# Late graph layers over pairs of batches: other slots for message passing, attention tiles and products, and the inverse root as exp of a logarithm

**Profiler page.** How to read it: one execution, slowest core, us unless ns; L and a number is a source line. 1 busy time by engine, 2 the same in 40 slices (tenths; PEclk the granted TensorE clock), 3 DMA queues, 4 the chain that set the end, 5 groups by cost and what they waited for, 6 DMA issues and landing times. The chain is left out here.

```text
span 2713.5 us, 37626 instructions
## 1 busy us (share of the span) xinstructions
PE 2582.7 (95%) x13467; PEld 1328.9 (49%) x13467; DVE 2099.2 (77%) x3220; ACT 1731.6 (64%) x3103; POOL 1411.3 (52%) x382
## 2 busy tenths in 40 slices
PE   7999999999999999999999999998999898997876
PEld 4554555455455545545555455555443444444544
DVE  7898898898888988988989889885744356357347
ACT  5777777777777777777777777775011343443666
POOL 6776777677777767767767777664410000000000
PEclk9999999999999999999999999999999999999898
DMA  4000000000000000000000000001000000000000
GB/s 110 13 9 13 9 9 13 9 9 13 9 9 13 9 13 9 9 13 13 9 13 12 9 13 10 12 5 28 1 0 1 0 1 5 4 1 4 5 8 9
DMA packets 106638, 30.49 MB, mean 11 GB/s; under 512 B 96151, under 2 KB 97239, under 8 KB 106455
## 3 DMA queue, kind: packets, MB, share of 16 engines
q1 hardware_dynamic: 106454, 28.08, 5.0%
HBM read 25.70 MB, written 2.36 MB: 10 GB/s over the span
## 5 line engine op out<-in xcount | busy, mean ns | idle before, releaser
L591 POOL TENSOR_SCALAR st_floor_l<-st_tiles 128x1024 bf16<-128x1024 f32 x288 | 1305.6, 4533 | 523.1 <-DVE st_tiles L409 523.1
L504 ACT ACTIVATE st_weights_t<-st_turn 128x512 f32<-128x512 f32 x1152 | 625.0, 599 | 423.6 <-PE st_turn L318 423.5
L409 DVE TENSOR_TENSOR st_tiles<-st_S,graph 128x1024 f32<-128x1024 f32 x576 | 703.4, 1221 | 165.0 <-PE st_S L309 163.0
L497 ACT ACTIVATE st_tiles<-st_tiles,st_neg_max 128x1024 f32<-128x1024 f32 x576 | 666.2, 1157 | 10.7 <-DVE st_neg_max L422 10.4
L318 PEld LDWEIGHTS st_turn<-ident,st_tiles 128*128 128x128 f32 x4608 | 492.9, 141 | 257.9 <-issue 129.6
L318 PE MATMUL st_turn<-ident,st_tiles 128*128 128x128 f32 x4608 | 579.2, 278 | 5.7 <-ACT st_tiles L497 4.6
L309 PE MATMUL st_S<-st_x_t,st_q 64*128 64x512 f32 x2048 | 510.1, 615 | 1.9 <-ACT st_q L510 1.2
L332 PE MATMUL st_mix<-st_weights_t,x_cur 128*64 128x512 f32 x2048 | 495.9, 605 | 0.0
L422 DVE CUSTOM_DVE_ANT_0 st_tiles<-st_tiles,st_floor_e 128x1024 f32<-128x1024 f32 x288 | 352.6, 1224 | 7.6
L422 DVE CUSTOM_DVE_ANT_0 st_tiles<-st_tiles,st_floor_l 128x1024 f32<-128x1024 f32 x288 | 351.1, 1219 | 0.0
L1095 DVE SCALAR_TENSOR_TENSOR x_cur<-la_wide,la_emb,x_cur 128x128 f32<-128x128 f32 x512 | 178.9, 351 | 172.4 <-PE la_wide L863 156.3
(11 more groups left out here) (167 smaller groups left out, 2169.5 us busy)
## 6 DMA issues: line engine op xcount, KB each, us to landing
st_scale<-st_scratch SPq DMA_DIRECT2D x128, 128.0 KB, 3.2
graph<-in_adj SPq DMA_DIRECT2D x8, 512.0 KB, 8.4
x_cur<-in_x SPq DMA_DIRECT2D x8, 256.0 KB, 4.7
out<-x_cur SPq DMA_DIRECT2D x8, 256.0 KB, 2.6
la_w<-in_L_gnn_weight SPq DMA_DIRECT2D x6, 256.0 KB, 4.4
st_scratch<-st_row_inv SPq DMA_DIRECT2D x64, 4.0 KB
st_head_w<-in_L_gnn_Wh SPq DMA_DIRECT2D x2, 256.0 KB, 3.8
st_out_w<-in_L_gnn_W_out SPq DMA_DIRECT2D x1, 256.0 KB, 11.2
```

The costliest lines, as they stand in the source:

```text
L409: dve.tensor_tensor(tiles[:, t % RING, :], S[:, slot, :], k["graph"][:, i, :], ALU.mult).then_inc(taken[slot], 1)
L497: act.activation(tiles[:, t % RING, :], tiles[:, t % RING, :], ACT.Exp, bias=neg_max[:, u % 4, i:i + 1], scale=-1.0, accum_out=row_sum[:, ...
L504: act.activation(weights_t[:, u % 2, g * TPH:(g + 1) * TPH, at(0, i, P)], bank.rearrange("p (t n) -> p t n", t=TPH), ACT.Copy).then_inc(fr ...
L591: pool.tensor_scalar(floor_l[:, p % 2, :], tiles[:, late(p) % RING, :], 0.0, NEG_HEADS, ALU.is_equal, ALU.mult).then_inc(floor_l_in, 1)
```

**Old kernel.**

- time, median of 3: 2717.05 us (2715.38 to 2717.62)
- profiled execution: its time, its span: 2715.27 us, 2713.5 us
- busy, whole span: TensorE 2582.7 us (95%), VectorE 2099.2 (77%), ScalarE 1731.6 (64%), GpSimd 1411.3 (52%)
- granted TensorE clock, mean: 0.981
- period 1, 1970 to 2122 us: 152 us, TensorE busy 140.12
- period 2, 2122 to 2317 us: 195 us, TensorE busy 175.97
- period 3, 2317 to 2508 us: 191 us, TensorE busy 171.59
- period 4, 2508 to 2640 us: 132 us, TensorE busy 110.25
- period 5, 2640 us to the end: 74 us, TensorE busy 42.78

**Computes.**

```
x = layernorm(x + L0(x, adj))  # 8-head masked dot-product attention, then an output attention
x = layernorm(x + L1(x, adj))  # Chebyshev orders 1, A, 2AA-1; a weight per node (16 parts)
x = layernorm(x + L2(x, adj))  # 3 rounds: effects = A v; h = relu([v, effects] W1' + b1); v = h W2' + b2
x = layernorm(x + L3(x, adj))  # additive attention: softmax(mask(leaky(src + dst))) h, then elu

def layernorm(x, eps=1e-5):
    return (x - mean(x)) / sqrt(var(x) + eps)      # over the 64 channels
```

**Patch.** Message passing takes five slots a round in place of four: one half of `effects`, a slot without a step, the other half, `hidden`, `news`. Tiles begin at slot 7 of a period, not 5, and the preparation of attention (turn, values, scores) at slot 2, not 0. On TensorE the products of a slot come ahead of mixing and turning back, and on VectorE `take_back` comes behind `accumulate`. On ScalarE `square` and `root` come behind the copies out of PSUM for preparation, message passing and Chebyshev. The inverse root, before Sqrt on ScalarE and a reciprocal on VectorE, becomes Ln and Exp on ScalarE, with one table set loaded ahead.

```diff
-    PRODUCTS, PASSING, TILES_FROM = 6, 6, 5
+    PRODUCTS, PASSING, TILES_FROM, PREPARE = 6, 6, 7, 2
+    def passing_part(s):
+        r, i = divmod(s - PASSING, 5)
+        return (r, ("effects", None, "effects", "hidden", "news")[i], i // 2) if 0 <= r < STEPS else (None, None, None)
-    norm_from.update({SLOTS * (p + 1) + PASSING + 4 * STEPS - 1: (2, p) for p in range(PAIRS)})
-    norm_from.update({SLOTS * (U // 2 + 2) + TILES_FROM + 10 + U % 2 * NT: (3, U) for U in range(B)})
+    norm_from.update({SLOTS * (p + 1) + PASSING + 5 * STEPS - 1: (2, p) for p in range(PAIRS)})
+    norm_from.update({SLOTS * (U // 2 + 2) + TILES_FROM + (18 if U % 2 else 9): (3, U) for U in range(B)})
...
# TensorE, in a slot
-                if prepared is not None and s == 0:
-                    turn_edge_x(prepared)
-                if prepared is not None and s == 1:
-                    edge_values(prepared)
-                if prepared is not None and s == 2:
-                    edge_scores(prepared)
                 if e is not None and 0 <= j < TILES:
                     turn_tile(TILES * e + j)
+                if prepared is not None and s == PREPARE:
+                    turn_edge_x(prepared)
+                if prepared is not None and s == PREPARE + 1:
+                    edge_values(prepared)
+                if prepared is not None and s == PREPARE + 2:
+                    edge_scores(prepared)
...
+                if c is not None and s >= PRODUCTS:
+                    products(c, s - PRODUCTS)
                 if e is not None and 2 <= j <= TILES and j % 2 == 0:
                     mixing(QUARTERS * e + j // 2 - 1)
                 if e is not None and 3 <= j <= TILES + 1 and j % 2 == 1:
                     back(QUARTERS * e + j // 2 - 1)
-                if c is not None and s >= PRODUCTS:
-                    products(c, s - PRODUCTS)
...
# VectorE
                 dve.wait_ge(rooted, i + 1)
-                dve.reciprocal(root, root).then_inc(inverted, 1)
-                dve.wait_ge(inverted, i + 1)
                 dve.tensor_tensor(X, X, rows_of(root), ALU.mult).then_inc(normed[kind], 1)
...
-                if e is not None and 3 <= j <= TILES + 1 and j % 2 == 1:
-                    take_back(QUARTERS * e + j // 2 - 1)
                 if slot - 2 in norm_from:
                     scale(*norm_from[slot - 2])
                 if slot - 1 in norm_from:
                     variance(*norm_from[slot - 1])
                 if c is not None and s >= PRODUCTS:
                     accumulate(c, s - PRODUCTS)
+                if e is not None and 3 <= j <= TILES + 1 and j % 2 == 1:
+                    take_back(QUARTERS * e + j // 2 - 1)
...
# ScalarE
-                act.activation(place, variance, ACT.Sqrt).then_inc(rooted, 1)
+                act.activation(place, variance, ACT.Ln).then_inc(logged, 1)
+                act.wait_ge(logged, i + 1)
+                act.activation(place, place, ACT.Exp, scale=-0.5).then_inc(rooted, 1)
...
+            act.preload_act_table_set("natural_log_exp_and_others")
```

More of the change, by code:

```diff
@@ L680, in late_layers @@
         mp_w_in, edge_w_in = sem("mp_w_in"), sem("edge_w_in")
-        summed, centred, squared, varied, rooted, inverted = (sem(name) for name in (
-            "summed", "centred", "squared", "varied", "rooted", "inverted"))
+        summed, centred, squared, varied, logged, rooted = (sem(name) for name in (
+            "summed", "centred", "squared", "varied", "logged", "rooted"))
         normed = [sem(f"normed{n}") for n in range(4)]
@@ L969, in _ @@
                 c, m, prepared = cheb_pair(period), passing_pair(period), edge_pair(period)
-                (e, j), part = edge_step(slot), s - PASSING
+                (e, j), (r, part, half) = edge_step(slot), passing_part(s)
                 if period == 0 and s == 1:
@@ L980, in _ @@
                     score_weights()
-                if prepared is not None and s == 0:
-                    turn_edge_x(prepared)
-                if prepared is not None and s == 1:
-                    edge_values(prepared)
-                if prepared is not None and s == 2:
-                    edge_scores(prepared)
                 if e is not None and 0 <= j < TILES:
                     turn_tile(TILES * e + j)
[L989 to L998, removed]
+                if prepared is not None and s == PREPARE:
[4 more added lines that the diff above has]
+                    edge_scores(prepared)
+                if m is not None and s == PASSING:
+                    states(m)
+                if m is not None and part == "effects":
+                    effects(m, r, half)
+                if m is not None and part == "hidden":
+                    hiddens(m, r)
+                if m is not None and part == "news":
+                    news(m, r)
                 if c is not None and s == 0:
@@ L1172, in _ @@
                         take_tile(TILES * e + j, 1)
-                if m is not None and 0 <= part < 4 * STEPS and part % 4 == 3:
-                    take_news(m, part // 4)
+                if m is not None and part == "news":
+                    take_news(m, r)
                 if c is not None and s == 3:
@@ L1327, in _ @@
                     take_tile(TILES * e + j)
+                if prepared is not None and s == PREPARE:
+                    take_edge_x(prepared)
+                if prepared is not None and s == PREPARE + 1:
+                    take_edge_values(prepared)
+                if prepared is not None and s == PREPARE + 2:
+                    take_edge_scores(prepared)
+                if m is not None and s == PASSING:
+                    take_states(m)
+                if m is not None and part == "effects":
+                    take_effects(m, r, half)
+                if m is not None and part == "hidden":
+                    take_hiddens(m, r)
+                if c is not None and s == 0:
+                    take_x(c)
+                if c is not None and s in (1, 2):
+                    take_first(c, s - 1)
                 if slot - 1 in norm_from:
@@ L1331, in _ @@
                     root(*norm_from[slot - 2])
[L1332 to L1349, removed]
                 if e is not None and 2 <= j <= TILES and j % 2 == 0:
@@ L1395, in _ @@
                 period, s = divmod(slot, SLOTS)
-                c, m, part = cheb_pair(period), passing_pair(period), s - PASSING
+                c, m, (r, part, _) = cheb_pair(period), passing_pair(period), passing_part(s)
                 if c is not None and s == 3:
@@ L1400, in _ @@
                     set_v(m)
-                if m is not None and 0 <= part < 4 * (STEPS - 1) and part % 4 == 2:
-                    keep(m, part // 4)
+                if m is not None and part == "hidden" and r < STEPS - 1:
+                    keep(m, r)
                 if period == 0 and 5 <= s < 5 + NT:
```

**Effect.** New time over old: 0.986, so faster.

The changed kernel takes 2678.47 us (2678.17 to 2679.43) against 2716.7 us (2715.38 to 2717.62): ratio 0.986, 95% interval 0.9843 to 0.9877, or 38 us less. Its profiled execution has a span of 2676.4 us.

What follows compares the result with a forecast made beforehand. The prediction took TensorE to set the pace in the full periods. From 2717 us it took 19 for covered waits and 8 for table loads, and added 4 lost in period 4: 2694 us, range 2672 to 2713.

Steps and rivals of the forecast that it cites:

- The sign and the time: Whole kernel: 2694 us, range 2672 to 2713; chances faster 0.80, within 0.2% 0.12, slower 0.08.
- The full periods and period 1: Periods 1 to 3: copy waits mostly covered by reordering; 8 us each for periods 2 and 3, 3 for period 1.
- lowered clock: Full periods: reordering can win only some 38 us of TensorE idle time and a few more of lowered clock.
- Effects spread over more slots: Periods 1 to 3: fewer slots with VectorE the longer engine; no size of its own, within about 19 us.
- Preparation among the Chebyshev matmuls: Full periods: helps cover copy waits, among them 11.4 us for the turned x; counted within about 19 us.
- Table loads: ScalarE: some 25 us of loads go, mostly hidden; 1.3 to 2.5 us per norm on the path, about 8.
- the first norm: One of the places where removed table loads show: 1.3 to 2.5 us gained, within the 8 us.
- The last message passing: Period 4: two more tiles inside the last pair's chain, and the last attention waits for it; 4 us lost.
- The other way that I named: Last two periods some 25 us longer from spread message passing and later tiles, full periods gain little: about 2725 us; slower 0.08.

**Why the prediction was right or wrong.**

The main cause of the gain, first. No single part makes the 38 us: they are the sum of gains that may overlap and of parts that cost. The largest gain measured by itself is a line that looks like bookkeeping: the norm of the fourth layer starts one slot earlier for the first batch of each pair. With that alone on the kernel before, it took 2698.7 us in place of 2716.5, 17.8 us less. In each full period a 3.73 us wait of TensorE shrank to 0.95 us and the products behind it ran in 2.85 us, not 5.4 to 5.5, and the two full periods fell by 5.5 and 6.2 us; the rest came at the end. The inverse root alone gave 8.2 us. With the old slots for message passing, tiles and preparation, undoing products ahead of mixing cost 11.4 us and undoing the copies ahead of `square` and `root` on ScalarE cost 14.5 us. These four sum to 51.9 us, and the kernel that has all of them with the old slots was 54 us faster than before (2663.75 us). Two of the four were measured as added to the kernel before and two as taken away from that faster one, so the sum is near, but no proof that they don't overlap. The new slots then take 14.7 us back. What the change puts first in its name, spaced message passing and later tiles, made the kernel slower than the rest of it alone.

**The sign and the time.** The forecast of 2694 us lay 15.5 us above the measured 2678.5 us, inside the range of 2672 to 2713; the gain was 38 us, not 23. That it lay inside owes something to luck: the gain of periods 1 to 3 was counted 18.6 us too low, and a loss of 6.3 us in period 0 was not counted at all.

**The full periods and period 1, counted at 19 us.** They gave 37.6: 15.0 and 13.5 us in the two full periods, counted at 8 each, and 9.1 in period 1, counted at 3. The mechanism was half right. TensorE did set the pace, and in the two full periods its waits at mixing and turning back for VectorE's tile copies fell from 18.2 to 6.6 us. But I counted the longest of these waits as a matter of the order on TensorE; it hung on the slot of the fourth layer's norm, which I never priced though it stood in the diff. I also said that only "a few more" us of lowered clock were to be had: with the norm one slot earlier, one block of products gained 2.64 us from the clock beside the 2.8 us of the wait, and with the old slots and all else changed the granted clock of both full periods was 1.00, not 0.96; TensorE was busy 169.2 us of the first of them, not 175.2, with the same 783 matmul records.

**Effects spread over more slots.** I expected this to help all three periods. It helped the one without tiles: 128.3 us, and 136.4 with four slots a round put back, where a 5 us wait for VectorE's `accumulate` returned, as I had argued. In period 2 it cost 3.7 us (179.25 against 175.52), in period 3 it gave 1.4 (180.40 against 181.76), and in the last message passing it cost 6.5 (106.67 against 100.14).

**Preparation among the Chebyshev matmuls.** The waits for ScalarE's copies of the turned x, 11.4 us at the values of attention and 5.5 at one turning back, went, but a 6.0 us wait for VectorE's norm (L1046) came in their place at the start of period 2 and a 6.6 us wait for a tile copy at the start of period 3. With the old slots, `square` and `root` behind the copies are enough to remove the waits for the turned x; with that order undone there, 15.4 us of them were back.

**Table loads, counted at 8 us.** Right in size, and in the main in place: the root alone gave 8.2 us, and undone in the changed kernel it cost 9.2. With the root alone the two full periods stayed at 194 to 195 us, while the stretch from the last product to the last pair's `states` lost 2.7 us, the one from its turn for attention to its first tile 3.9 and the last one 3.0. Undone in the changed kernel, though, it cost 3.8 us in the full periods too, and at the first norm, where I counted some gain, none showed (1890.25 us up to the turn of pair 0 with the root alone, 1889.40 before). Neither run parts the loads from the reciprocal on VectorE, 0.19 to 0.25 us for each norm, which went with them. The Trainium skill (ScalarE: Activation LUTs, What ACT_TABLE_LOAD costs) gives 1283 ns for a load and about 1380 ns more for a drain; the trace agrees on 1283 ns. By the Trainium skill's 2.66 us the 20 loads ahead of roots and exps would be some 53 us, as an estimate. In the timeline of the kernel before, the load follows the copy ahead of it at once and the root follows the load at once, so 1.3 us is what a switch cost here, and the trace shows no drain:

```profile
2470.01 0.60 ACT L1280 ACTIVATE graph<-la_thin 128x512 f32<-128x512 f32 x1 [4.26 <-PE la_thin L943]
2470.63 1.28 ACT L1206 ACT_TABLE_LOAD   x1
2471.92 0.21 ACT L1206 ACTIVATE la_std<-la_var 128x8 f32<-128x8 f32 x1
```

**The last message passing, counted at 4 us lost.** It lost 9.9 us (96.75 to 106.67), and the stretch ahead of it, from the last product to `states`, gained 9.3 (30.17 to 20.90). Part of that is the later tiles, of which none stands ahead of `states` any more: with four slots a round that stretch took 18.4 us with the later tiles and preparation and 24.9 without. I named the right stretch for the cost and undersized it: with the old slots the last message passing took 89.97 us at a granted clock of 1.00, with the new ones 106.67 at 0.93. The other way that I named, later slots that lengthen the last two periods by some 25 us, came about in part: from the last product to the end the new slots took 206.7 us and the old ones 194.1, but the kernel before had taken 213.4.

**Not foreseen: period 0.** `square` behind the Chebyshev copies holds up the first norms there: the period took 91.6 us in place of 85.3, and 86.9 with that order undone. In the changed kernel the period shows it so (timeline):

```profile
1908.07 1.23 DVE L1046 TENSOR_TENSOR x_cur<-x_cur,la_std 128x1024 f32<-128x1024 f32 x1 [3.41 <-ACT la_std L1208]
...
1914.62 1.28 DVE L1077 COPY la_first_nat<-la_thin 128x512 f32<-128x512 f32 x2
...
1915.45 16.36 PE L851 MATMUL la_thin<-la_graph_t,la_first_nat 128*128 128x512 f32 x32 [5.96 <-DVE la_first_nat L1077]
```

VectorE waits for ScalarE's root and does steps of the norms of three pairs late; the copy that the second order needs stands behind them, and TensorE waits 5.96 us for it.

What stays open: the norm's slot was not undone in the changed kernel, nor both orders at once; its 17.8 us are those on the kernel before, and in the changed one the slot behind it holds no step of message passing, so it may be worth less there. The five slots with tiles from slot 5 and preparation at slot 0 were not tried: by the plan of the slots, the norm that preparation needs would then be scaled only in the slot in which preparation starts.

**What to carry to other kernels.**

Where engines run fixed programs in slots, list what each slot holds on the engine that feeds the busy one: here a norm's four passes under 7 us of matmuls held nothing up, and one slot later they stopped the busy engine for 3.7 us. Try the parts of such a change apart and in pairs: here two orders were worth 11 and 14 us with the old slots, 3 and -5 us with the new ones, and the new slots that the change is named after cost 15. The 23 table loads took 29.5 us of ScalarE, and without them and the reciprocal the kernel was 8 to 9 us faster, most of it behind the last products: price such a load by where its result is waited for, not by the number of loads.

**What the runs showed of the hardware.**

One wait cost most of its length once more through the clock: behind 3.73 us of standing, a block of products took 5.49 us at a granted clock of 0.50, and behind 0.95 us of standing the same block took 2.85 us at 1.00. These are the lower and the upper level of TensorE, 1.2 and 2.4 GHz. The Trainium skill (TensorE: Matmul & The Clock Gate, Part 1) says that the gate in front of the array passes half of the clock's pulses or all of them, depending on how busy the engine has been of late; the trace agrees, with 0.50 and 1.00 at these two places. The length of the wait just ahead doesn't settle it: late in the last message passing of the changed kernel, 16 matmuls of mixing (L958) behind waits of 1.46 and 1.17 us took 3.68 us at a granted clock of 0.50, where they take 1.95 us elsewhere. The late layers use Ln, Exp, Prelu, Relu, Square and Copy on ScalarE, and one table load of 1.28 us was enough for all of them.
